# A fused graph layer on one core: the outer factor of each propagation, the order of VectorE's early work, and the low products of weights

**Profiler page.** The page is one execution under the profiler, slowest core; times in us unless marked ns, Lnnn a source line. Parts: engine busy times, 40 slices in busy tenths (PEclk is TensorE's granted clock), DMA queues, the critical chain, the costliest instruction groups (busy, mean ns, idle before and its releaser), DMA issues.

```text
span 84.6 us, 1186 instructions
## 1 busy us (share of the span) xinstructions
PE 80.0 (95%) x398; PEld 65.0 (77%) x398; DVE 65.3 (77%) x111; ACT 47.7 (56%) x93; POOL 12.3 (15%) x21
## 2 busy tenths in 40 slices
PE   6999999985999999999999999999999999999970
PEld 4579878854888877688888888888888888888960
DVE  2799999975795899999999355691488499796670
ACT  6099999939599599789940092560446220220500
POOL 6100700299235320000000011000000000000000
PEclk9999999999999999999999999999999999999999
DMA  0894679999999996088910590002840000000033
GB/s 14 256 315 182 137 176 345 407 398 399 409 378 403 298 302 209 0 245 300 401 53 0 123 372 1 0 0 36 303 157 8 0 0 0 0 0 0 0 124 124
DMA packets 6805, 14.54 MB, mean 172 GB/s; under 512 B 784, under 2 KB 1040, under 8 KB 6800
## 3 DMA queue, kind: packets, MB, share of 16 engines
q1 hardware_dynamic: 5152, 9.23, 34.5%
q0 software_dynamic: 1648, 5.24, 18.6%
HBM read 9.75 MB, written 0.52 MB: 122 GB/s over the span
## 4 chain that ended last, share of the span: by engine, by line
PE 73%; ACT 13%; DMA 4%; POOL 3%; issue 3%; DVE 1%; SPq 0%; POOLq 0%; ACTq 0%
PE bank L714 25%; PE bank L771 17%; PE bank L852 13%; PE bank L822 11%; ACT wdst_r L307 4%; DMA x_sb<-x 4%; PE bank L840 3%; POOL sup_scale L258 3%; PE bank L787 2%; ACT w_hi L283 2%; ACT scratch L314 2%; ACT t_hi L324 1%; ACT scratch L328 1%; PE bank L682 1%; ACT u L317 1%
## 5 line engine op out<-in xcount | busy, mean ns | idle before, releaser
L450 DVE TENSOR_TENSOR w_lo<-raw,w_hi 128x1024 fp32r<-128x1024 f32 x14 | 16.5, 1220 | 0.0
L771 PE MATMUL bank<-wdst_r,src_r 128*128 128x512 f32 x64 | 15.5, 391 | 0.0
L307 ACT ACTIVATE wdst_r<-onehot,ew_hi 128x256 fp32r<-128x256 bf16 x32 | 13.9, 502 | 0.1
L771 PEld LDWEIGHTS bank<-wdst_r,src_r 128*128 128x128 f32 x64 | 11.9, 188 | 2.4
L714 PE MATMUL bank<-w_hi,t_hi 128*128 128x512 f32 x44 | 11.1, 392 | 0.0
L714 PE MATMUL bank<-w_hi,t_lo 128*128 128x512 f32 x44 | 11.0, 390 | 0.0
L299 ACT ACTIVATE w_hi<-raw 128x1024 fp32r<-128x1024 f32 x10 | 10.0, 1055 | 1.2 <-DMA raw<-wt 1.2
L822 PE MATMUL bank<-w_lo,t_hi 128*128 128x512 f32 x40 | 10.2, 393 | 0.0
L714 PEld LDWEIGHTS bank<-w_hi,t_hi 128*128 128x128 f32 x44 | 8.2, 188 | 2.0 <-issue 0.3
L421 DVE TENSOR_TENSOR onehot<-iota,ed 128x512 bf16<-128x512 bf16 (+1 forms) x14 | 9.6, 763 | 0.0
L714 PEld LDWEIGHTS bank<-w_hi,t_lo 128*128 128x128 f32 x44 | 8.3, 188 | 1.8
(11 more groups left out here) (118 smaller groups left out, 120.8 us busy)
## 6 DMA issues: line engine op xcount, KB each, us to landing
raw<-wt SPq DMA_DIRECT2D x6, 1024.0 KB, 5.7
src_r<-onehot POOLq DMA_DIRECT2D x2, 1024.0 KB, 10.8
src_r<-onehot POOLq DMA_DIRECT2D x4, 512.0 KB, 4.3
raw<-w SPq DMA_DIRECT2D x2, 512.0 KB, 4.6
w_hi<-wt POOLq DMA_DIRECT2D x1, 1024.0 KB, 7.3
x_sb<-x SPq DMA_DIRECT2D x2, 256.0 KB, 3.2
row_bias<-rows SPq DMA_DIRECT2D x1, 512.0 KB, 8.4
row_bias<-rows SPq DMA_DIRECT2D x1, 256.0 KB, 2.5
```

Of the source, the lines that this page charges most:

```text
L307: nc.scalar.activation(wdst_r[:, c, part], onehot[:, c // QUAD, 1, c % QUAD], ACT.Copy, scale=scale[:, c:c + 1]).then_inc(made, 1)
L450: nc.vector.tensor_tensor(w_lo[slot][:, part], raw[:, s % RAW, part], w_hi[slot][:, part].bitcast(F32), ALU.subtract).then_inc(wlo_made, 1)
L771: mm = nc.tensor.matmul(aw_ps[m][:], src_r[:, c % SRC_RING, m * P:(m + 1) * P], wdst_r[:, c].rearrange("p t n -> p (t n)"), start=c == 0, ...
```

**Old kernel.**

| what | value |
|---|---|
| time, median of 3 (lowest to highest) | 86.34 us (86.31 to 86.37) |
| profiled execution: its own time, its span | 86.34 us, 84.6 us |
| PE matmul busy | 80.0 us (95%), 398 matmuls |
| DVE, ACT, POOL busy | 65.3, 47.7, 12.3 us |
| PE in the chain that ended last | 73% |
| granted TensorE clock | 1.0 of full speed |

**Task.**

```python
# x: (256, 512); src, dst: 4096 edges with edge_weight
h = relu(layernorm(x)); adj = set(1.0 at [src, dst]) + eye; deg = adj.sum(1)
x = x + (deg**-0.5 * adj * deg**-0.5.T) @ (h @ W0) + bias0
xn = layernorm(relu(layernorm(x))) * gamma + beta
degw = segment_sum(edge_weight, src);  dinv = degw**-0.5   (0 where degw is 0)
prop(h) = segment_sum(-dinv[src] * edge_weight * dinv[dst] * h[src], dst)
T0 = xn; T1 = prop(T0); Tk = 2 prop(Tk-1) - Tk-2
out = sum over k = 0..4 of Tk @ chebW[k].T + cheb_b
x = x + xn @ linW.T + lin_b + leaky(out)
```

**Change tried.** Four parts:

- P keeps one factor of `dinv` (by rows of `aw`, taken by ScalarE for the high part and VectorE for the low part). The propagation sums go into `y_ps`, banks of their own, and VectorE multiplies them by `dinv` of the row when it adds them to Z_k less b_(k+2), which it makes beforehand (`z_less`). `spread_dinv` and the diagonals are gone. The high parts of b3 move from VectorE to ScalarE, and GpSimd takes the bias off b2.
- VectorE waits for `sup_scale` before the low products of chunks 4 to 7, and adds the bias to `x_sb` after the low parts of `sup` rather than before.
- The low products of chunks 8 and 9 move from VectorE to ScalarE.
- `z_low` takes a weight's pieces one after the other, both halves of rows in each.

```diff
-LOW_BY_ACT = [0, 1, 2, 3, 10, 11, 12, 13]
+LOW_BY_ACT = [0, 1, 2, 3, 8, 9, 10, 11, 12, 13]
-        z_ps = {4: pair_a, 3: pair_b, 2: pair_c, 1: pair_d, 0: pair_a}
-        lin_ps = pair_b
-        last_ps = (pair_b[1], pair_c[1])
+        z_ps = {4: pair_a, 3: pair_b, 2: pair_c, 1: pair_d, 0: pair_b}
+        y_ps = pair_a
+        lin_ps = pair_c
+        last_ps = (pair_c[1], pair_d[1])
 # GpSimd, at its end
+            for h in range(NH):
+                pool.wait_ge(b32_made, NH * 2 + h + 1)
+                nc.gpsimd.tensor_tensor(b32[0][:, h], b32[2][:, h], row_bias[:, 1],
+                                        ALU.subtract).then_inc(b2c_made, 1)
 # ScalarE
-            wdst(0, range(9, 11))
-            wdst(1, range(10, 11))
-            wdst(0, range(11, 12))
-            wdst(1, range(11, 12))
+            wdst(0, range(9, 10))
+            wdst(1, range(8, 10))
+            for c in (10, 11):
+                wdst(0, range(c, c + 1))
+                wdst(1, range(c, c + 1))
...
-            act.wait_ge(p32_made, NH)
-            nc.scalar.activation(p_hi[:], p32[:], ACT.Copy).then_inc(phi_made, 1)
+            act.wait_ge(dinv2_made, 1)
+            for h in range(NH):
+                nc.scalar.activation(p_hi[:, h], aw[:, h], ACT.Copy, scale=dinv_m2[:, h:h + 1]).then_inc(phi_made, 1)
+            for h in range(NH):
+                act.wait_ge(z_done, 1)
+                nc.scalar.activation(b32[3][:, h], z_ps[3][h][:], ACT.Copy).then_inc(z3_copied, 1)
             high(5)
-            b_copy(1, 3)
-            high(6)
-            for i, k in ((2, 2), (3, 1)):
+            for i, k in ((1, 3), (2, 2), (3, 1)):
+                if i == 2:
+                    high(6)
 # VectorE
+            dve.wait_ge(sscale_made, 1)
             wdst_low(4, 4)
-            add_bias(0)
             for h in range(NH):
-                dve.wait_ge(sscale_made, 1)
                 dve.wait_ge(suphi_made, h + 1)
                 nc.vector.scalar_tensor_tensor(out=sup_lo[:, h], in0=sup_ps[h][:], ...)
-            wdst_low(8, 2)
+            add_bias(0)
...
+            def z_less(k):
+                dve.wait_ge(z_done, K - 1 - k)
+                for h in range(NH):
+                    ...
+                    nc.vector.tensor_tensor(b32[k][:, h], z_ps[k][h][:], b32[k + 2 if k else 0][:, h],
+                                            ALU.subtract).then_inc(less_made, 1)
 # b_step
-                    nc.vector.tensor_tensor(b32[k][:, h], z_ps[k][h][:], b32[k + 2][:, h],
-                                            ALU.subtract).then_inc(b32_made, 1)
+                    nc.vector.scalar_tensor_tensor(out=b32[k][:, h], in0=y_ps[h][:], scalar=dinv[:, h:h + 1],
+                                                   in1=b32[k][:, h], op0=ALU.mult, op1=ALU.add).then_inc(b32_made, 1)
...
-            (diag_hi and diag_lo, two operations of each)
-            dve.wait_ge(bc_done, 1)
-            for h in range(NH):
-                nc.vector.scalar_tensor_tensor(out=p32[:, h], in0=aw[:, h], scalar=dinv_m2[:, h:h + 1],
-                                               in1=bc_ps[:, 0:N], op0=ALU.mult, op1=ALU.mult).then_inc(p32_made, 1)
-            dve.wait_ge(phi_made, 1)
-            nc.vector.tensor_tensor(p_lo[:], p32[:], p_hi[:].bitcast(F32), ALU.subtract).then_inc(plo_made, 1)
+            for h in range(NH):
+                dve.wait_ge(phi_made, h + 1)
+                nc.vector.scalar_tensor_tensor(out=p_lo[:, h], in0=aw[:, h], scalar=dinv_m2[:, h:h + 1],
+                                               in1=p_hi[:, h].bitcast(F32), op0=ALU.mult,
+                                               op1=ALU.subtract).then_inc(plo_made, 1)
             low(4, 0)
             low(4, 1)
-            for h in range(NH):
-                b_high(1, 3, h)
+            z_less(2)
+            b_step(1, 3)
+            for h in range(NH):
                 b_low(1, 3, h)
             low(5, 0)
             low(5, 1)
+            z_less(1)
             b_step(2, 2)
...
-            b_step(3, 1, between=lambda: b2_less_bias(0))
+            b_step(3, 1)
             for h in range(NH):
                 b_low(3, 1, h)
-            b2_less_bias(1)
+            z_less(0)
 # TensorE, z_low
-                for h in range(NH):
-                    for c in range(DC):
-                        pe.wait_ge(wlo_made, PIECE * s + c // PC + 1)
+                for p in range(PIECE):
+                    pe.wait_ge(wlo_made, PIECE * s + p + 1)
+                    for h in range(NH):
+                        for c in range(p * PC, (p + 1) * PC):
 # TensorE, propagate
-                            mm = nc.tensor.matmul(z_ps[k][h][:], pt[:, m, h * P:(h + 1) * P], bt[:, m],
-                                                  start=False, stop=n == 2 and m == NH - 1)
+                            mm = nc.tensor.matmul(y_ps[h][:], pt[:, m, h * P:(h + 1) * P], bt[:, m],
+                                                  start=n == 0 and m == 0, stop=n == 2 and m == NH - 1)
 # TensorE, the sequence
-            spread_dinv()
...
-            propagate(1, 3)
+            propagate(1)
             z_low(4, z_ps[1])
+            pe.wait_ge(z3_copied, NH)
             z_first(5, z_ps[0])
```

More of the change, by code:

```diff
@@ L129, in build @@
         aw = sb("aw", [P, NH, N], F32)
-        diag_hi = sb("diag_hi", [P, NH, P], F32R)
-        diag_lo = sb("diag_lo", [P, NH, P], F32R)
-        p32 = sb("p32", [P, NH, N], F32)
         p_hi = sb("p_hi", [P, NH, N], F32R)
@@ L150, in build @@
         sup_ps, aw_ps = pair_c, pair_d
-        deg_ps, bc_ps = pair_a[0], pair_a[0]
-        z_ps = {4: pair_a, 3: pair_b, 2: pair_c, 1: pair_d, 0: pair_a}
-        lin_ps = pair_b
-        last_ps = (pair_b[1], pair_c[1])
+        deg_ps = pair_a[0]
+        z_ps = {4: pair_a, 3: pair_b, 2: pair_c, 1: pair_d, 0: pair_b}
+        y_ps = pair_a
+        lin_ps = pair_c
+        last_ps = (pair_c[1], pair_d[1])
         in_edges, in_ew, in_cols = sem("in_edges"), sem("in_ew"), sem("in_cols")
@@ L189, in build @@
             "aw_done", "alo_made", "aw_made", "guard1", "guard2", "dpow_made", "dinv_made", "dinv2_made"))
-        diag_made, bc_done, p32_made, phi_made, plo_made = (sem(n) for n in (
-            "diag_made", "bc_done", "p32_made", "phi_made", "plo_made"))
+        phi_made, plo_made = sem("phi_made"), sem("plo_made")
+        z3_copied, less_made = sem("z3_copied"), sem("less_made")
         z_done = sem("z_done")
@@ L275, in _ @@
             nc.gpsimd.tensor_tensor(dpow[:], deg_safe[:], half_neg[:], ALU.pow).then_inc(dpow_made, 1)
+            pool.wait_ge(in_bias1, 16)
+            for h in range(NH):
+                pool.wait_ge(b32_made, NH * 2 + h + 1)
+                nc.gpsimd.tensor_tensor(b32[0][:, h], b32[2][:, h], row_bias[:, 1],
+                                        ALU.subtract).then_inc(b2c_made, 1)
         @block.scalar
@@ L371, in _ @@
                                          scale=col_gb[:, 0, c:c + 1], bias=col_gb[:, 1, c:c + 1]).then_inc(made, 1)
-            def b_copy(i, k):
-                for h in range(NH):
-                    act.wait_ge(y_done, NH * i + h + 1)
-                    nc.scalar.activation(b32[k][:, h], z_ps[k][h][:], ACT.Copy).then_inc(b32_made, 1)
             wdst(0, range(17, 18))
@@ L381, in _ @@
             wdst(0, range(18, 22))
-            b_copy(0, 4)
+            for h in range(NH):
+                act.wait_ge(y_done, h + 1)
+                nc.scalar.activation(b32[4][:, h], z_ps[4][h][:], ACT.Copy).then_inc(b32_made, 1)
             wdst(0, range(22, 32))
@@ L539, in _, with b_step @@
                                         ALU.subtract).then_inc(xlo_made, 1)
[L541 to L545, removed]
+            def z_less(k):
+                dve.wait_ge(z_done, K - 1 - k)
                 for h in range(NH):
-                    if between and h == 1:
-                        between()
+                    if k:
+                        dve.wait_ge(b32_made, NH * (2 - k) + h + 1)
+                    else:
+                        dve.wait_ge(b2c_made, h + 1)
+                    nc.vector.tensor_tensor(b32[k][:, h], z_ps[k][h][:], b32[k + 2 if k else 0][:, h],
+                                            ALU.subtract).then_inc(less_made, 1)
+            def b_step(i, k):
+                for h in range(NH):
+                    if i == 1:
+                        dve.wait_ge(z3_copied, h + 1)
+                    else:
+                        dve.wait_ge(less_made, NH * (i - 2) + h + 1)
                     dve.wait_ge(y_done, NH * i + h + 1)
-                    nc.vector.tensor_tensor(b32[k][:, h], z_ps[k][h][:], b32[k + 2][:, h],
-                                            ALU.subtract).then_inc(b32_made, 1)
+                    nc.vector.scalar_tensor_tensor(out=b32[k][:, h], in0=y_ps[h][:], scalar=dinv[:, h:h + 1],
+                                                   in1=b32[k][:, h], op0=ALU.mult, op1=ALU.add).then_inc(b32_made, 1)
```

(58 more changed lines are left out.)

**Effect.** The edit saved 1.4% of the run time.

| kernel | median us | lowest to highest | executions |
|---|---|---|---|
| before | 86.33 | 86.29 to 86.37 | 6 |
| changed | 85.25 | 84.68 to 86.14 | 6 |

The ratio of the times is 0.9862, 95% interval 0.9819 to 0.9905: 1.1 us less by the medians. The profiled execution took 85.18 us.

A forecast was written before the change was run, and what follows sets the result against it. TensorE was taken to bound the kernel, gapless from about 20 us, so only removed matmuls or its one earlier wait count. 86.34 - 1.2 - 0.32 = 84.8, plus 0.1 for edges: 84.9 us, range 84.5 to 85.5.

The forecast's parts named there:

- the power on GpSimd: Before the first product with `sup_hi`: with VectorE waiting, the power ends by 17.4 and TensorE resumes 1.2 us sooner.
- The two matmuls that spread `dinv` over the columns: On TensorE's chain: these two matmuls go, 0.32 us less.
- P's earlier readiness: At P: it is ready earlier than before, and nobody waited for it, so no gain was counted.
- what is added lies off the path, if slack holds: VectorE's subtractions before each propagated sum, two of about 0.69 us a round, mostly fit in before the sums arrive.
- 1.3 us of slack: Second round: from the last low part's end at 69.52 to its reader's first matmul at 70.80.
- From about 20 us to the end TensorE runs without a gap: Only matmuls taken away, or TensorE's one earlier wait of 1.16 us, shorten the kernel.
- the other matmuls keep their number and size: TensorE's matmuls apart from the two of the spread stay the same; no time was counted for them.
- Plus 0.1 for such edges: Added to the sum of 84.8 us for ScalarE's longer work and the cast weight's landing, giving 84.9 us.
- the cast weight's landing: Second stage's start: the weight must land nearly as soon as TensorE, now earlier, wants it; no size of its own.
- ScalarE's longer work: Before `u`: two extra chunks add about 0.8 us where 1.0 us was idle; may cost 0.1 us.

**Why the prediction was right, and where a step missed.**

The prediction was 84.9 us (84.5 to 85.5), faster; measured were 85.25 us, 0.9862 of before with a 95% interval of 0.9819 to 0.9905.

**The main cause of the gain is the power on GpSimd, as predicted.** Before the change, GpSimd's power of two columns, which makes the scale of `sup`, took 2.58 us while VectorE made low products and added a bias, and TensorE idled 1.16 us for it. With VectorE waiting for the scale it takes 0.73 us, and TensorE reaches `sup_hi` 1.15 us sooner; 1.2 was forecast. With VectorE's early order alone undone (its wait for the scale taken out and the bias add put back in front), the power is at 2.58 us again, TensorE's idle time at 1.16, and the kernel at 85.75 us (85.57 to 85.84): of the 1.15 us, 0.50 show in the median. The page "SBUF — State Buffer" of the Trainium skill, section "Who interferes with whom", says that a VectorE instruction with two SBUF inputs contends with a GpSimd instruction that reads SBUF. The traces agree: both of VectorE's operations there have two inputs in SBUF, and the power ended 0.59 us behind the second of them.

**The two matmuls that spread `dinv` over the columns: right.** The 0.32 us is gone from TensorE's chain, and P's earlier readiness brought nothing, as said. But the step "what is added lies off the path, if slack holds" missed: part of the 0.32 was given back. The prediction counted VectorE's extra subtractions against 1.3 us of slack, which they did respect, and left out the bias subtraction that moved to GpSimd. It runs beside VectorE's low parts of b2 and stretches those from 0.69 us each to 1.21 and 1.77; the last weight's low parts come late, and the linear product takes 2.87 us for 2.72. With that subtraction on VectorE both figures are back at 0.69 and 2.72. With `spread_dinv` kept and the rest of the change made, the part of the kernel behind the start of the second stage takes 51.59 us instead of 51.33: the outer factor's part of the change is worth 0.26 us in the traces and nothing that can be told in the medians. The 1.3 us of slack was itself misread: they run from the end of the last low part of b2 (69.52) to the first matmul of the propagation (70.80), which reads the high part. The first that reads a low part began at 71.70, 2.2 us behind; the reading was too low, and nothing hung on it.

**"From about 20 us to the end TensorE runs without a gap", and "the other matmuls keep their number and size": the second is true, the first missed a gain.** There was a gap, at the low products of the second stage's first weight. TensorE used to run through all four chunks of the low weight for one half of the rows and met the second piece before VectorE had made it: the load for the third product stood idle 0.47 us until 34.95, and the eight matmuls took 2.16 us. In the new order four products come before the second piece is needed, and the eight take 1.81. With the old order put back alone, the load waits 0.51 us again and the stretch behind the start of the second stage takes 51.77 us instead of 51.33. With the new order and `spread_dinv` kept it is 51.59 against 51.97 before. So the order gives about 0.4 us, which no term of the sum held.

**"Plus 0.1 for such edges" is the term that was mis-sized.** The prediction named the cast weight's landing (the transfer that brings the second stage's first weight) and ScalarE's longer work. ScalarE's two extra chunks filled its idle time before `u`, and `u` began 0.11 us behind its input where it was 0.04 before; no kernel without them was run. The cast weight's part is larger: issued at 19.90 it landed near 29.4, and from the first product with `sup_hi` to the second stage TensorE took 10.44 us where it was 10.13. With the cast issued first it takes 10.08, and the kernel 84.87 us (84.48 to 85.65). The profiled execution of the changed kernel besides came 0.30 us later to the low products of W0, in code that the change doesn't touch; over the kernels of the experiments that start lay between 16.59 and 17.05, so it is not counted to the change. In the two profiles +0.31, +0.15 and +0.30 stand against the 0.1, and the missed 0.4 us of gain hid more than half of the excess. That the time came out within 0.4 us of the forecast is in part luck: two errors of opposite sign.

**What no step foresaw is the spread of the executions**, 84.68 to 86.14 where before had 86.29 to 86.37. The traces show transfers that can now be the last thing TensorE waits for. One is the cast weight: 0.75 us in an execution of 86.07 us, of the kernel with cast and first chunk moved. Another is the first group of copied one-hot rows: 0.75 us in one of 85.95 us, with `spread_dinv` kept, and 0.84 us in one of 86.29 us, with the low products by halves again. Ahead of both is W0, for which GpSimd waits before it issues the first copies: at 10.38, 9.77 and 9.55 us in these three, at 9.61 in the changed kernel, at 8.70 in the kernel before, and at 8.43 in the quickest execution profiled, of 84.48 us. But that issue alone doesn't decide: at 9.55 it was earlier than the changed kernel's 9.61, and the rows still landed 10.9 us later, at 20.43. With VectorE's early order undone the executions lay within 0.27 us, though the copies were issued at 9.75 there; while TensorE sat idle for the scale, the copied rows had time to land. Against this reading stands the kernel with the bias subtraction on VectorE: its four executions lay within 0.38 us, though TensorE waited 0.36 us for the cast weight in one of them. So that the landings make the spread is what these profiles suggest; it was not shown, by a kernel without them or otherwise. The cast moved alone left a spread of 1.17 us, cast and first chunk moved together one of 1.27. Why a landing comes earlier or later is open.

**What to carry to other kernels.**

When an engine's tiny operation takes several times its usual length, look at what the neighbour that it contends with runs at that moment: a wait put in front of the neighbour's unurgent work can shorten the kernel, and moving work to GpSimd "for nothing" can lengthen VectorE's critical operations. Taking away an idle stretch also takes away the slack that every transfer behind it had; read, before the change, how long ahead of its reader each transfer lands, and price those that come within a microsecond. A wait between matmuls can stand in the profile at the weight load, with nothing at the matmul, so read the rows of both and compare the time of the whole group.

**What the runs showed of the hardware.**

- GpSimd found no gap between two VectorE operations issued one behind the other: with VectorE's early order undone, the power stood from 16.31 to 18.89 beside 1.22 and 0.68 us of them, though it had begun 0.17 us before the first, and was through 0.59 us after the second. The slowing goes both ways: beside GpSimd's subtraction VectorE's operation of 0.69 us took 1.21 and 1.77.
- A group of eight matmuls took 2.16 us instead of 1.81 where the load for the third had stood idle 0.47 us for another engine's result; the list of TensorE's matmul waits showed nothing there, and the chain 0.04 us.
- A load of 1 MB issued in the busy stretch (about 400 GB/s from 15 to 30 us) took 7.3 us to land in the kernel before, 9.5 in the changed kernel, and 8.2 to 12.0 us in the six others. Against the changed kernel it was issued 2.1 us earlier in one and landed 1.2 us earlier, and issued 1.7 us earlier in another and landed 0.9 us later.
